# Two graph attention layers: a new order of the last tiles, and three small steps per tile on other engines

**Profile.** One profiled execution on the slowest core, in us unless ns is written; L12 is line 12 of the kernel. 1 busy time (PEld: TensorE's weight loads), 2 busy tenths in 40 slices (PEclk: granted clock), 3 DMA queues, 4 the chain that ended last, 5 costly groups with the idle time before them and its releaser, 6 DMA issues.

```text
span 856.3 us, 17732 instructions
## 1 busy us (share of the span) xinstructions
PE 827.4 (97%) x7139; PEld 715.4 (84%) x7139; DVE 789.3 (92%) x1010; ACT 759.5 (89%) x731; POOL 224.3 (26%) x446
## 2 busy tenths in 40 slices
PE   7499999999999999999999999999999999999996
PEld 7478888888898888889888888988888898888775
DVE  3999999999999999999999999999999999999655
ACT  3899999999999999999999999999999999999563
POOL 2033222323322233332122333212232321222100
PEclk9789999999999999999999999999999999999999
DMA  9998786666688666667866666787766678621000
GB/s 213 238 134 169 151 150 104 119 130 132 139 153 153 102 125 129 131 137 152 155 107 122 128 131 135 151 154 116 121 122 135 132 148 155 102 41 23 1 5 10
DMA packets 39969, 106.07 MB, mean 124 GB/s; under 512 B 11088, under 2 KB 23504, under 8 KB 32208
## 3 DMA queue, kind: packets, MB, share of 16 engines
q0 software_dynamic: 20864, 66.06, 53.4%
q1 hardware_dynamic: 18592, 38.80, 12.7%
q10 hardware_dynamic: 432, 0.07, 0.1%
HBM read 138.48 MB, written 2.10 MB: 164 GB/s over the span
## 4 chain that ended last, share of the span: by engine, by line
PE 87%; DVE 7%; ACT 3%; issue 2%; DMA 1%; POOLq 0%; POOL 0%; ACTq 0%; DVEq 0%
PE sums L408 24%; PE work L288 24%; PE sums L432 12%; PE work L379 6%; PE work L380 6%; PE work L384 6%; PE sums L433 6%; DVE att L845 2%; DVE att1T L937 1%; PE sums L438 1%; PE work L313 1%; DMA att<-x 1%; DVE att L1038 0%; ACT att L614 0%; DVE mask L826 0%
## 5 line engine op out<-in xcount | busy, mean ns | idle before, releaser
L288 PE MATMUL work<-ident,att 128*128 128x128 f32 x2072 | 255.8, 275 | 14.4 <-DVE att L1038 11.8
L288 PEld LDWEIGHTS work<-ident,att 128*128 128x128 f32 x2072 | 233.7, 142 | 21.8 <-DVE att L1038 12.1
L408 PE MATMUL sums<-h_all,att0T 128*128 128x128 f32 x2048 | 245.3, 276 | 0.0
L408 PEld LDWEIGHTS sums<-h_all,att0T 128*128 128x128 f32 x2048 | 237.4, 193 | 0.0
L432 PE MATMUL sums<-k_parts,att1T 128*128 128x257 f16 x1024 | 182.2, 274 | 0.2
L433 PE MATMUL sums<-k_parts,att1T 128*128 128x129 f16 x1024 | 177.2, 218 | 0.0
L937 DVE SCALAR_TENSOR_TENSOR att1T<-work,att1T 128x1024 f16<-128x1024 f32 x128 | 152.5, 1212 | 10.5 <-ACT att1T L647 10.4
L647 ACT ACTIVATE att1T<-work 128x1024 f16<-128x1024 f32 x126 | 128.8, 1029 | 31.1 <-PE work L288 31.1
L858 DVE SCALAR_TENSOR_TENSOR att<-att,cut 128x2048 f32<-128x2048 f32 x62 | 145.3, 2349 | 0.1
L897 DVE CUSTOM_DVE_ANT_0 att<-att,mask 128x2048 f32<-128x2048 f32 x62 | 141.8, 2290 | 1.8 <-ACT att L632 1.8
L632 ACT ACTIVATE att<-work 128x1024 f32<-128x1024 f32 x128 | 127.4, 1026 | 17.3 <-PE work L384 17.3
(11 more groups left out here) (123 smaller groups left out, 671.2 us busy)
## 6 DMA issues: line engine op xcount, KB each, us to landing
mask<-adj POOLq DMA_DIRECT2D x31, 1024.0 KB, 8.7
mask_zero<-zero_cols SPq DMA_DIRECT2D x29, 1024.0 KB, 4.9
mask_zero<-adj POOLq DMA_DIRECT2D x29, 1024.0 KB, 11.8
att<-x SPq DMA_DIRECT2D x4, 512.0 KB, 6.7
k_parts<-ks POOLq DMA_DIRECT2D x2, 1024.0 KB, 19.8
x_sb<-x SPq DMA_DIRECT2D x32, 64.0 KB, 2.7
out<-x SPq DMA_DIRECT2D x32, 64.0 KB, 4.8
mask<-adj POOLq DMA_DIRECT2D x2, 512.0 KB, 6.7
```

What stands on the lines that cost most here:

```text
L288: mm = pe.transpose(place[:, b * P:(b + 1) * P], source(c * PER + b), ident[:, :])
L408: mm = pe.matmul(acc0, att0T[:, k * P:(k + 1) * P], h_all[:, k, :], start=(k == 0), stop=(k == BLOCKS - 1))
```

**Starting point.**

| what | before |
|---|---|
| median of 3 runs | 854.97 us (854.88 to 858.23) |
| profiled execution: time, span | 858.11 us, 856.3 us |
| TensorE busy | 827.4 us (97%) |
| VectorE busy | 789.3 us (92%) |
| ScalarE busy | 759.5 us (89%) |
| GpSimd busy | 224.3 us (26%) |
| TensorE busy, 795 to 810 us | 14.34 of 15 us |
| TensorE busy, 820 to 830 us | 8.98 of 10 us |
| TensorE busy, 830 to 840 us | 9.96 of 10 us |
| TensorE busy, 840 to 857 us | 9.02 of 17 us |

**Reference program.**

```python
def layer0(x, W, a, adj):
    h = x @ W
    e = leaky_relu((h @ a_src)[:, None] + (h @ a_dst)[None, :], 0.2)
    valid = (adj > 0) & (h.sum(axis=1) != 0)[None, :]
    att = where(valid, softmax(where(valid, e, NEG), axis=1), 0.0)
    L = valid.sum(axis=1)
    attention = where(att >= 1e-4, att, 0.0) * L[:, None]
    attention = where((att.max(axis=1) > 1e-4)[:, None], attention, 0.0)
    return elu(h + attention @ h)

def layer1(qs, ks, adj):
    scores = leaky_relu(qs @ ks.T, 0.2)
    attn = softmax(where(adj > 0, scores, NEG_BIG), axis=1)
    return attn @ ks

x = layernorm(x + layer0(x, W, a, adj))
return layernorm(x + layer1(x, ks, adj))
```

**Patch.** For every tile `y_neg` is made by ScalarE as relu(-y) instead of by VectorE as min(y, 0), and the exponential takes it with scale -1. `low0`, the exponential plus the features, goes from VectorE to GpSimd, and so does layer 1's `normalise1`, except for the last tile. VectorE's `finish1` gets a wait for an earlier `x2`. The last three tiles instead of the last two now have an order of their own on TensorE, ScalarE and VectorE. Of the last tile VectorE makes the high part of chunk 3 alone, ScalarE that of chunk 2 too, and its sum of layer 1 goes to the other PSUM bank. The new order of the last slots is shown for its end; of the steps ahead of it the diff only changes the order.

```diff
-BY_VECTOR = (2, 3)
+BY_VECTOR = (3,)
...
+        last_acc1 = bank6[:, 0:2 * D + 1]
...  TensorE
             def sum1(u, c):
+                acc = acc1 if u < TILES - 1 else last_acc1
                 pe.wait_ge(low1, 4 * u + c + 1)
                 if c == 0:
-                    if u > 0:
+                    if u == TILES - 1:
+                        pe.wait_ge(y_ready, TILES)
+                        pe.wait_ge(q_low, TILES)
+                    elif u > 0:
                         pe.wait_ge(res1_ready, u)
...
+                score(last, 3)
+                sum1(last - 1, 0)
+                sum1(last - 1, 1)
+                sum1(last - 1, 2)
+                turn1(last, 0, False)
+                turn1(last, 1, False)
+                turn1(last, 2, False)
+                sum1(last - 1, 3)
+                sum1(last, 0)
+                turn1(last, 3, False)
+                sum1(last, 1)
+                sum1(last, 2)
+                sum1(last, 3)
...
-            for t in range(EARLY_SLOTS + 1, TILES - 2):
+            for t in range(EARLY_SLOTS + 1, TILES - 3):
                 slot(t)
             last_slots()
...  ScalarE
             def elu_exp(t):
+
+                act.wait_ge(y_ready, t + 1)
+                nc.scalar.activation(y_neg[t % 2][:, :], y[t % 2][:, :], ACT.Relu, scale=-1.0).then_inc(y_neg_ready, 1)
                 act.wait_ge(y_neg_ready, t + 1)
-                nc.scalar.activation(y_exp[t % 2][:, :], y_neg[t % 2][:, :], ACT.Exp).then_inc(y_exp_ready, 1)
+                nc.scalar.activation(y_exp[t % 2][:, :], y_neg[t % 2][:, :], ACT.Exp,
+                                     scale=-1.0).then_inc(y_exp_ready, 1)
...
                 last_raise1(2)
-                copy1(t, 0)
-                copy1(t, 1)
+                copy1(last, 0)
+                copy1(last, 1)
+                copy1(last, 2)
                 last_raise1(3)
...  VectorE, residual0
-                dve.wait_ge(y_ready, t + 1)
-                nc.vector.tensor_scalar(y_neg[p][:, :], y[p][:, :], 0.0, None, ALU.min).then_inc(y_neg_ready, 1)
...  VectorE, elu
-                dve.wait_ge(y_exp_ready, t + 1)
-                dve.wait_ge(x_in[p], 16 * (t // 2 + 1))
-                nc.vector.tensor_tensor(low0[p][:, :], y_exp[p][:, :], x_sb[p][:, :], ALU.add).then_inc(low0_ready, 1)
...  VectorE, finish1
+                if w >= 2:
+                    dve.wait_ge(x2_ready, w - 1)
...  VectorE, slot
                 mask1(u, 0)
-                if w >= 1:
-                    normalise1(w - 1)
                 mask1(u, 1)
...
-                finish1(t - 1)
-                for c in range(CHUNKS):
-                    if c in BY_VECTOR:
-                        last_high1(c)
-                    low_part1(t, c)
-                normalise1(t - 1)
-                finish1(t)
-                normalise1(t)
+                low_part1(last, 0)
+                low_part1(last, 1)
+                low_part1(last, 2)
+                last_high1(3)
+                low_part1(last, 3)
+                finish1(last - 1)
+                finish1(last)
+                last_normalise1()
...  GpSimd
+            def low_part0(t):
+                p = t % 2
+                pool.wait_ge(y_exp_ready, t + 1)
+                pool.wait_ge(x_in[p], 16 * (t // 2 + 1))
+                nc.gpsimd.tensor_tensor(low0[p][:, :], y_exp[p][:, :], x_sb[p][:, :], ALU.add).then_inc(low0_ready, 1)
+
+            def normalise1(w):
+                p = w % 2
+                pool.wait_ge(rstd1_ready, w + 1)
+                if w >= 2:
+                    pool.wait_ge(out_sent[p], 16 * (w // 2))
+                nc.gpsimd.tensor_scalar(x2[p][:, :], res1[p][:, :], mv1[p][:, 0:1], rstd1[p][:, :], ALU.subtract,
+                                        ALU.mult).then_inc(x2_ready, 1)
...
                 if t + 2 < TILES:
                     offset0(t + 2)
                 if 1 <= t < TILES:
+                    low_part0(t)
                     deviation0(t)
                 if t >= 2:
                     deviation1(t - 2)
+                    if t - 2 < TILES - 1:
+                        normalise1(t - 2)
                 if t + 1 < TILES:
                     coefficient(t + 1)
```

More of the change, by code:

```diff
@@ L431, in sum1 @@
                     part = slice(k * P, (k + 1) * P)
-                    pe.matmul(acc1, high1T[:, part], k_parts[:, k, 0:2 * D + 1], start=(k == 0), stop=False)
-                    mm = pe.matmul(acc1[:, D:], low1T[:, part], k_parts[:, k, D:2 * D + 1], start=False, stop=(k == BLOCKS - 1))
+                    pe.matmul(acc, high1T[:, part], k_parts[:, k, 0:2 * D + 1], start=(k == 0), stop=False)
+                    mm = pe.matmul(acc[:, D:], low1T[:, part], k_parts[:, k, D:2 * D + 1], start=False, stop=(k == BLOCKS - 1))
                 mm.then_inc(summed1, 1)
@@ L522, in last_slots @@
             def last_slots():
-                t = TILES - 2
-                score(t - 1, 3)
-                for c in range(CHUNKS):
[L526 to L563, removed]
+                last = TILES - 1
+                score(last - 3, 3)
+                turn0(last - 2, 0)
@@ new lines, in last_slots @@
+                turn0(last - 2, 1)
+                turn0(last - 2, 2)
+                turn0(last - 2, 3)
+                sum0(last - 2, 0)
+                sum0(last - 2, 1)
+                turn1(last - 3, 0, True)
+                turn1(last - 3, 1, True)
+                sum0(last - 2, 2)
+                sum0(last - 2, 3)
+                sum1(last - 4, 2)
+                sum1(last - 4, 3)
+                turn1(last - 3, 2, True)
+                turn1(last - 3, 3, True)
+                sum1(last - 3, 0)
@@ new lines, in last_slots @@
+                turn_q(last - 2)
+                sum1(last - 3, 1)
+                score(last - 2, 0)
+                score(last - 2, 1)
+                score(last - 2, 2)
+                sum1(last - 3, 2)
+                score(last - 2, 3)
+                turn0(last - 1, 0)
+                sum1(last - 3, 3)
+                turn0(last - 1, 1)
+                turn0(last - 1, 2)
+                turn0(last - 1, 3)
+                sum0(last - 1, 0)
+                sum0(last - 1, 1)
+                turn1(last - 2, 0, True)
@@ new lines, in last_slots @@
+                sum0(last - 1, 2)
+                sum0(last - 1, 3)
+                turn1(last - 2, 1, True)
+                turn1(last - 2, 2, True)
+                turn1(last - 2, 3, True)
+                sum1(last - 2, 0)
+                sum1(last - 2, 1)
+                turn_q(last - 1)
+                sum1(last - 2, 2)
+                score(last - 1, 0)
+                score(last - 1, 1)
+                score(last - 1, 2)
+                turn0(last, 0)
+                score(last - 1, 3)
@@ new lines, in last_slots @@
+                turn0(last, 1)
+                sum0(last, 0)
+                turn0(last, 2)
+                sum0(last, 1)
+                turn0(last, 3)
+                turn1(last - 1, 0, True)
+                sum0(last, 2)
+                sum0(last, 3)
+                sum1(last - 2, 3)
+                turn1(last - 1, 1, True)
+                turn1(last - 1, 2, True)
+                turn_q(last)
+                turn1(last - 1, 3, True)
+                score(last, 0)
+                score(last, 1)
@@ L565, in _ @@
+                score(last, 2)
+                score(last, 3)
[11 more added lines that the diff above has]
+                sum1(last, 3)
             first_slot()
@@ new lines, in last_slots @@
+                copy0(last - 2, 0)
+                copy0(last - 2, 1)
+                copy0(last - 2, 2)
+                raise1(last - 3, 0)
+                raise1(last - 3, 1)
+                copy0(last - 2, 3)
+                bend0(last)
+                elu_exp(last - 2)
+                copy1(last - 3, 0)
+                copy1(last - 3, 1)
+                raise0(last - 1, 1)
+                q_high_part(last - 2)
+                copy1(last - 3, 2)
+                copy1(last - 3, 3)
@@ new lines, in last_slots @@
+                bend1(last - 2, 0)
+                bend1(last - 2, 1)
+                raise0(last, 0)
+                bend1(last - 2, 2)
+                copy0(last - 1, 0)
+                bend1(last - 2, 3)
+                raise0(last, 1)
+                copy0(last - 1, 1)
+                raise1(last - 2, 0)
+                copy0(last - 1, 2)
+                copy0(last - 1, 3)
+                raise1(last - 2, 1)
+                copy1(last - 2, 0)
+                elu_exp(last - 1)
+                copy1(last - 2, 1)
@@ new lines, in last_slots @@
+                copy1(last - 2, 2)
+                copy1(last - 2, 3)
+                q_high_part(last - 1)
+                bend1(last - 1, 0)
+                bend1(last - 1, 1)
+                bend1(last - 1, 2)
+                copy0(last, 0)
+                bend1(last - 1, 3)
+                copy0(last, 1)
```

(90 more changed lines are left out.)

**Effect.** Run time went up by 0.63%.

The changed kernel takes 861.41 us in the median of 6 runs (861.21 to 863.96), against 855.72 us before (6 runs beside them): the ratio is 1.0063, with a 95% interval of 1.0048 to 1.0078. It is slower by about 5.7 us. The profiled executions took 861.31 us with a span of 859.5 us after, and 858.11 us with 856.3 us before.

What follows compares the result with a forecast made beforehand. The prediction took TensorE to set the time in the long middle, with x1's chain to it without slack. From 854.97 us it added 6.5 for the slots and took off 2 for the end: 859.5 us, range 850.5 to 867.

Steps and rivals of the forecast that it cites:

- No work taken off VectorE can give back more than about 3 us: Long middle: TensorE is busy 642.23 of 645 us, so less VectorE work returns at most about 3 us.
- x1 is without slack at the turn: Layer 0's normalised x1 ends at 404.86 us on VectorE; TensorE's turn of it starts at 404.91.
- The chain grows by about 0.55 us: Way to x1: negative part on ScalarE and GpSimd's add, 0.45 us, plus hand-overs, 0.1, delay VectorE's next step.
- The wait ahead of the reciprocal takes up 0.28 us, and 0.25 us reach the turn: VectorE's wait for TensorE absorbs half the delay; about 0.25 us then reaches TensorE's turn of x1 in each slot.
- 27 slots, 6.5 us: The delay reaching TensorE's turn of x1, over some 27 slots, was to cost 6.5 us.
- The new end gives 2 us: Last tiles: a 1.14 us copy leaves VectorE's chain and TensorE's idle time may partly fill; 2 us counted as gain.
- The hoped-for idle time of TensorE: Between 795 and 840 us TensorE idles 1.7 us; the new order might fill part of it.
- The strongest way to the other side: Both moved steps fit VectorE's two waits and the end brings 4 us: 851 or 850 us; faster had chance 0.18.
- the two large terms: The forecast's loss of 6.5 us over some 27 slots and its gain of 2 us at the new end.

**Why the prediction was right in direction, and which sizes were off.**

The main cause, outright: in each slot TensorE waits 0.17 us longer for the normalised x1 of layer 0, because the negative part on ScalarE and the sum of exponential and features on GpSimd lie one after the other on the way to x1. Slots of 24.87 us became 25.04 us, 4.3 us over 25 slots, of 5.7 us in all (861.41 against 855.72 us). With the negative part back on VectorE, or the sum, the slots take 24.87 us again, and the kernel 855.70 or 856.06 us, beside 855.82 us before. With the new end and none of the three moved steps it takes 854.81 us.

- "No work taken off VectorE can give back more than about 3 us": nothing contradicts it. VectorE's busy time in the 645 us of the middle fell from 621.32 to 595.43 us, and nothing came back for it; with one step or the other moved alone the slots kept their 24.87 us to a hundredth. The bound was read from TensorE's busy time, though, and that is a weak measure here: it hid the new wait too (641.86 us after against 642.23 before, with 0.7% fewer matmuls in the same 645 us).
- "x1 is without slack at the turn": right. From the end of x1 to the turn it is 0.05 us before, and as much after, where TensorE does wait: what reached x1 reached the turn.
- "The chain grows by about 0.55 us": right, 0.56 us (2.14 against 1.58 us from the start of ScalarE's copy of chunk 1 to VectorE's residual step `res`). The negative part takes 0.30 us, as estimated from the exponential, and GpSimd's sum 0.46, where 0.45 was estimated.
- "The wait ahead of the reciprocal takes up 0.28 us, and 0.25 us reach the turn": the term was mis-sized. About 0.40 us were taken up, and 0.17 us per slot got through. With the sum back on VectorE, `res` came 0.34 us late and the reciprocal still stood where it was. The idle time in the row is the distance between two instructions as they ran; but the reciprocal needs nothing of the aggregate ahead of it, and when VectorE is late it starts 0.08 us before that one ends (403.31 us, against 403.21 plus 0.18). So the wait could take up 0.36 us. Another 0.04 came from the reciprocal itself, 0.13 us after the change and 0.17 before it.
- "27 slots, 6.5 us": 27 times the 0.25 us stated is 6.75 us, and 25 slots gave 4.3 us. The forecast took all slots alike, but from the turn of tile 0 to that of tile 3 it is 1.15 us more. At the second tile's turn TensorE waits 1.09 us for x1 in place of 0.54: the whole 0.55 us got through. With layer 1's normalisation back on VectorE this stretch loses 1.14 us, and with all three steps back nothing (74.70 us as before).
- "The new end gives 2 us": mis-sized. Alone it gives 1 us (854.81 against 855.82 us). All of it lies behind the turn of the last tile, 27.74 us to the end in place of 28.86, which is about the one copy of 1.14 us that VectorE no longer makes; no run separates the copy from the new order. The hoped-for idle time of TensorE did not shorten the stretch from tile 28 to tile 31 (74.32 against 74.31 us), though between 795 and 840 us it fell from 1.7 to 1.1 us. And with the longer chain that stretch loses 0.82 us, so that 0.4 us of gain are left from tile 28 on.
- The strongest way to the other side, that both steps fit into VectorE's waits: half true, and in the slots of the middle only. Each fits there alone (0.21 and 0.34 us of about 0.4), the two do not. Of the 4 us that this case expected from the end, 1 us came with the new end alone.

The errors in the two large terms went against each other, so it is in part luck that the number came close: the slots and the first tiles lost 5.5 us in place of 6.5, and from tile 28 on 0.4 us were gained in place of 2. The kernel before took 855.72 us in the median of six runs, where the forecast started from 854.97 of three, and 0.6 us the traces do not place. Together this makes the forecast of 859.5 us 1.9 us less than the 861.41 us measured.

**What to carry to other kernels.**

Moving a small step off a busy engine is paid on the chain that it lies on, not in busy time. Before moving, take the chain's length from the last instruction that is tied to the engine that sets the time (here ScalarE's copy, which waits for TensorE) to the next instruction that this engine waits for, and set the added durations and hand-overs against the waits on that way. Slack is a threshold: two steps that each cost nothing (0.21 and 0.34 us here) can cost together (0.56 us, where about 0.4 fit), so each is best measured alone and with the other. The slack of the middle need not be there at the ends: at the second tile's turn all 0.55 us got through. Where TensorE sets the time, look for new waits in the weight loads, as the matmuls' busy time hid a wait of 0.17 us here.

**What the runs showed of the hardware that I had not expected.**

GpSimd's small steps can take far longer than their work. After the change the coefficient of layer 0, one value per partition, takes 3.53 us in nearly every slot, where it took 0.29 us before. Rows of GpSimd and VectorE from one slot after, then from late slots, and last the coefficient before with what GpSimd starts next:

```profile
405.85 1.94 POOL L1384 TENSOR_SCALAR x<-res,mv,rstd 128x128 f32<-128x128 f32 x1
...
409.63 3.53 POOL L1354 TENSOR_SCALAR coef<-gate,rz 128x1 f32<-128x1 f32 x1
412.02 1.43 POOL L1322 DMA_DIRECT2D mask_zero<-adj  x1
...
409.64 2.34 DVE L925 SCALAR_TENSOR_TENSOR att<-att,cut 128x2048 f32<-128x2048 f32 x1
411.90 1.22 DVE L903 TENSOR_SCALAR mask_zero<-mask_zero 128x4096 bf16<-128x4096 bf16 x1
...
784.99 0.29 POOL L1354 TENSOR_SCALAR coef<-gate,rz 128x1 f32<-128x1 f32 x1
854.45 0.81 POOL L1384 TENSOR_SCALAR x<-res,mv,rstd 128x128 f32<-128x128 f32 x1
...
407.32 0.29 POOL L1283 TENSOR_SCALAR coef<-gate,rz 128x1 f32<-128x1 f32 x1
407.55 1.26 POOL L1251 DMA_DIRECT2D mask_zero<-adj  x1
```

The long one ends at 413.16 us, just behind VectorE's mask step (411.90 plus 1.22), and VectorE's two steps have their usual lengths. The Trainium skill says in "SBUF — State Buffer", under "Who interferes with whom", that a VectorE step with two inputs from SBUF and a GpSimd step that reads SBUF contend, that a VectorE step in a two-port mode and a GpSimd step do too, and that in the latter case whoever issues first holds the shared ports for the whole instruction while the other waits. The trace agrees that GpSimd waited: by its record the coefficient stood through both of VectorE's steps, and at 784.99 us, with neither beside it, it took 0.29 us. The starts say the same of the first of the two steps: GpSimd's next record begins 2.39 us behind the coefficient's, just behind the end of that step (411.98 us), where it was 0.23 us before. Which of the two was first at 409.63 and 409.64 us the rows do not tell. GpSimd's normalisation of layer 1, 1.94 us in this slot, took 0.81 us near the end.

What moved the coefficient beside these steps is the normalisation ahead of it on GpSimd: with that back on VectorE it takes 0.29 us again. The long waits are most of the 93 us that GpSimd's busy time grew by in the middle, as the 24 coefficients between 100 and 700 us make 83.4 us, against 7.1 before. They cost no time here: with the sum alone or the negative part alone moved, the coefficient took 3.46 and 3.47 us in the mean, and the slots kept their 24.87 us. On a chain to TensorE such a wait could cost.
